# Moving 12 of the 1088 difference tiles of the distance stage from VectorE to ScalarE

## The edit

The time that the planner assumes for a ScalarE tile goes from 1.42 to 1.37. The same loop then gives ScalarE 3 more of the 272 tiles of each quarter, 504 in all instead of 492; VectorE makes 584 instead of 596. Nothing else is edited.

```diff
-ACT_TILE, DVE_TILE, DVE_MERGE = 1.42, 0.93, 1.70
+ACT_TILE, DVE_TILE, DVE_MERGE = 1.37, 0.93, 1.70
```

## The program it belongs to

```python
x = x + _L0_conv_ref(_ln_c(x), L0_conv_W)      # forward value: the negative L1 distance
...
P, ho, wo = _patches(x)                         # 3x3 patches, pad 1
Wc = W.reshape(F, -1)
Wch = Wc.reshape(F // CHUNK, CHUNK, K)
def chunk_fn(wc):
    return jnp.sum(jnp.abs(wc[None, :, :, None] - P[:, None, :, :]), axis=2)
neg_l1 = -jax.lax.map(chunk_fn, Wch)
```

## The kernel as it stood

| | before |
|---|---|
| time, median of 3 | 1145.81 us (1143.94 to 1146.1) |
| the profiled execution | 1144.64 us |
| its span, slowest core (core 3) | 1142.8 us |
| spans of all cores | 1136.6 to 1142.8 us |
| TensorE busy | 1087.1 us (95%) |
| VectorE busy | 902.1 us (79%) |
| ScalarE busy | 866.2 us (76%) |
| first ScalarE tile of the distance stage | 38.73 us |
| first use of the stage's sums (quarters of x) | 741.52 us |

### One profiled run, no edit

How to read it: one execution, slowest core, us unless ns; L and a number is a source line. 1 busy time by engine, 2 the same in 40 slices (tenths; PEclk the granted TensorE clock), 3 DMA queues, 4 the chain that set the end, 5 groups by cost and what they waited for, 6 DMA issues and landing times. The chain is left out here.

```text
span 1142.8 us, 28572 instructions; the slowest of 8 cores (1136.6 to 1142.8 us)
## 1 busy us (share of the span) xinstructions
PE 1087.1 (95%) x12897; PEld 593.7 (52%) x12897; DVE 902.1 (79%) x1113; ACT 866.2 (76%) x837; POOL 17.6 (2%) x124
## 2 busy tenths in 40 slices
PE   6999999999999999999999999959999999989896
PEld 4554556554554553545654545535655555545542
DVE  6999999899999999999999999734766666603311
ACT  5999999999999999999999999813656655500210
POOL 1000000000000000000000000000000000200010
PEclk8999999999999999999999999989999999989998
DMA  6000004000003100002200000099111101269996
GB/s 172 2 23 23 2 1 103 2 1 2 2 2 69 35 1 2 2 2 48 56 2 1 2 2 29 2 252 270 41 31 32 36 27 50 52 141 343 342 320 207
DMA packets 27139, 78.04 MB, mean 68 GB/s; under 512 B 4094, under 2 KB 13248, under 8 KB 24920
## 3 DMA queue, kind: packets, MB, share of 16 engines
q1 hardware_dynamic: 24922, 72.21, 21.7%
q10 hardware_dynamic: 1648, 3.20, 1.1%
q0 software_dynamic: 448, 0.80, 0.3%
HBM read 66.75 MB, written 9.44 MB: 67 GB/s over the span
## 5 line engine op out<-in xcount | busy, mean ns | idle before, releaser
L647 PE MATMUL a_acc<-a_diff,a_selectors 128*32 128x378 f32 (+3 forms) x8704 | 697.9, 480 | 15.3 <-ACT a_diff L421 9.5
L421 ACT ACTIVATE a_diff<-s_fp,a_neg 128x1512 f32<-128x1512 f32 (+2 forms) x388 | 550.9, 2458 | 6.4 <-PE a_acc L647 6.3
L647 PEld LDWEIGHTS a_acc<-a_diff,a_selectors 128*32 128x32 f32 x8704 | 371.8, 110 | 339.3 <-issue 206.6
L556 DVE TENSOR_SCALAR a_diff<-a_z,a_w 128x1458 f32<-128x1458 f32 (+2 forms) x532 | 493.8, 994 | 9.9 <-PE a_acc L647 9.0
L421 ACT ACTIVATE a_diff<-a_z,a_neg 128x1512 f32<-128x1512 f32 (+2 forms) x104 | 150.7, 1545 | 6.0 <-DVE a_z L266 4.2
L959 PEld LDWEIGHTS bm_gp<-h_hats,k_mat 128*128 128x128 bf16 x2048 | 92.6, 97 | 77.1 <-ACT h_gf L1052 37.5
L568 DVE SCALAR_TENSOR_TENSOR a_diff<-a_z,a_w,a_diff 128x1512 f32<-128x1512 f32 x64 | 114.5, 1789 | 0.7
L959 PE MATMUL bm_gp<-h_hats,k_mat 128*128 128x96 bf16 (+1 forms) x2048 | 112.2, 206 | 1.6 <-PEq L665 1.5
L1052 ACT ACTIVATE bm_gf<-bm_gp 128x384 f32<-128x384 f32 (+1 forms) x128 | 58.1, 496 | 46.7 <-PE bm_gp L959 46.5
L1020 DVE COPY h_gf<-bm_gp 128x384 f32<-128x384 f32 (+1 forms) x128 | 66.5, 561 | 32.8 <-PE bm_gp L959 32.6
L1020 DVE COPY bm_gf<-bm_gp 128x384 f32<-128x384 f32 (+1 forms) x128 | 66.8, 561 | 29.2 <-PE bm_gp L959 29.1
(11 more groups left out here) (227 smaller groups left out, 437.6 us busy)
## 6 DMA issues: line engine op xcount, KB each, us to landing
k_w1a<-in_w SPq DMA_DIRECT2D x10, 2048.0 KB, 21.2
a_cand<-in_mat SPq DMA_DIRECT2D x4, 2048.0 KB, 17.3
k_mat<-in_w SPq DMA_DIRECT2D x4, 2048.0 KB, 46.3
k_mat<-scratch_mat_parts SPq DMA_DIRECT2D x12, 512.0 KB, 30.4
scratch_mat_parts<-a_mpart SPq DMA_DIRECT2D x4, 768.0 KB, 7.3
scratch_utab<-h_gf SPq DMA_DIRECT2D x5, 576.0 KB, 10.4
bm_uc<-scratch_utab SPq DMA_DIRECT2D x5, 576.0 KB, 4.3
k_mat<-in_idft SPq DMA_DIRECT2D x2, 1274.0 KB
```

The lines of the kernel that those rows point to most:

```text
L421: act.activation(placed(n, g, t), image(t, source), ACT.Relu, bias=neg[:, t.j, t.tap, g:g + 1]).then_inc(act_tile, 1)
L556: dve.tensor_scalar(placed(n, g, t), image(t), scalar, None, ALU.max).then_inc(dve_tile, 1)
L647: mm = pe.matmul(to, selectors[:, t.j * PER_GROUP:(t.j + 1) * PER_GROUP], at, start=(n == 0), stop=(n == STEPS - 1), skip_group_check=True)
```

## Forecast, written ahead of the run

The prediction took ScalarE to set the pace over most of the distance stage, with TensorE close behind. Its terms, 16.8 - 8.3 - 1.5 = +7.0 us, gave 1152.8 us, range 1148.5 to 1157.5 us.

## Measured

Run time went up by 0.73%.

The changed kernel takes 1153.83 us, median of 4 executions, against 1144.88 us for the kernel before beside it. The ratio is 1.0073 with a 95% interval of 1.0056 to 1.0091, so it is slower by 6.4 to 10.4 us of 1145, 8.4 us at the ratio itself. Some executions ran slower at a lowered clock, among them one of the four of the changed kernel (1286.82 us); the medians of this document hold them, the ratios do not.

What follows compares the result with a forecast made beforehand.

Steps and rivals of the forecast that it cites:

- ScalarE as the pace-setter: Distance stage: ScalarE sets the pace over most of it, tiles every 1.44 us from SBUF, 1.39 us from PSUM.
- The cost of the 12 tiles: Distance stage: 3 more SBUF and 9 more PSUM tiles on ScalarE add 16.8 us of work.
- What ScalarE's idle time absorbed: First part of the distance stage: extra ScalarE work fills its waits for TensorE, taking off 8.3 us.
- The backlog at the end: End of the distance stage: TensorE's 4.5 us behind ScalarE's last tile shrink by 1 or 2, counted as 1.5 us.
- VectorE's relief: Distance stage: 11 us taken from VectorE, worth something only in the first part, where ScalarE still waits.
- The strongest way to the other side: Distance stage: TensorE's pace already sets ScalarE's 1.39 us spacing; about 1144 us; chances 0.05 faster, 0.10 within 0.2%.

## Review

### Why the prediction was right, and which terms were off

The main cause, stated outright: ScalarE's load set the pace of the distance stage before the change in its last two thirds, from about 274 us on, and the change added 12 tiles to ScalarE, 8 of them there. With 12 extra ScalarE instructions alone, each making a tile a second time, in the old order and with nothing taken from VectorE, the kernel took 1157.14 us against 1145.67. With the 12 tiles left out of ScalarE again, in the new order, it took 1142.97 us. The changed kernel took 1153.83 us. The load is thus both enough for the loss and needed for it.

**Where the loss lies.** ScalarE makes a copy of spectral values (line L403) at fixed places; the fourth comes at 274 us before. Counted from ScalarE's first tile and as the mean of eight cores, the changed kernel reached this copy 2.0 us sooner (255.3 against 257.3 us) and took 11.0 us more for the rest (478.2 against 467.1), 1.38 us for each of the 8 tiles added there. In the first part ScalarE's load did not set the time: leaving out 4 of its tiles there changed nothing in the kernel before (257.3 us) and nothing in the changed kernel (255.3 us). Taking VectorE's tiles away gave the 2.0 us. Only with 8 ScalarE tiles more there, in the kernel with 24 tiles moved, was the copy later than before (258.5 us), and with 4 more and no relief of VectorE by 0.8 us. From 175 to 275 us TensorE was shown busy for all 100 us, and 5.6 of the 8.2 us that ScalarE waited for TensorE's release of buffers lie there; that TensorE evens out the early differences is read from this and was not tested by itself.

**ScalarE as the pace-setter.** The prediction read this, for most of the stage, from runs of tiles without idle time, 1.39 us apart from PSUM and 1.44 us from SBUF. It held from 274 us on, and it allowed for an early part in which ScalarE still waits. A quarter of the stage (68 of its 272 steps) took 174.23 us before and 178.36 us after, 4.13 us for 3 tiles, 1.38 us each. The busy shares would not have told it: in 100 us of the steady part before (440 to 540 us), TensorE was busy 99.15, ScalarE 100.00 and VectorE 98.96 us. The Trainium skill, "Perfetto Trace Analysis", section "Identifying the Most-Contended Engine", warns that the busy share of the matmuls is not a good measure of how close TensorE is to its limit. The runs agree: a TensorE at 99.15% still had at least 174.23 - 170.96 = 3.3 us a quarter to gain, which came when 3 ScalarE tiles a quarter were left out.

**The cost of the 12 tiles.** The prediction had 3 x 1.44 + 9 x 1.39 = 16.8 us of work. The spacing held (1.389 us in the long run before, 1.392 after), and adding up what the traces show gives nearly the same: the stage grew by 9.1 us, ScalarE's waits for TensorE fell from 8.2 to 2.8 us (5.4), a wait of ScalarE for VectorE's row sums at about 95 us went from 1.4 us to nothing, and the wait at the end fell by 0.3. That is 16.2 us, so this term was right within 4%. The SBUF spacing also fits the Trainium skill, "ScalarE: Activation LUTs", section "What ACT_TABLE_LOAD costs": it gives (N + 335) / 1.2 ns for an activation of N values in each partition whose bias is read from a column with one value for each partition, and an overlap of about 93 ns back to back. An estimate by that page for ScalarE's mean tile of 1497 values is 1.53 us, and 1.43 us with the overlap; the trace has 1.44 us from SBUF, and 1.39 us from PSUM, slightly less than the estimate.

**What ScalarE's idle time absorbed.** Predicted: 8.3 us, all of its waits for TensorE in the stage. Measured: 5.4 us of those waits, and 1.4 us of the wait for VectorE, together 6.8 us. The prediction assumed that no wait would be left; 2.8 us were. This term was over-sized by 1.5 us.

**The backlog at the end.** TensorE summed on for 4.5 us after the last ScalarE tile, and the prediction took this for a backlog that a slower ScalarE would clear. Predicted: the time between ScalarE's last tile and TensorE's last sum shrinks by 1.5 us. Measured: ScalarE's wait for TensorE's last sums went from 4.60 to 4.28 us. This term was over-sized by 1.2 us. The step failed because these microseconds did not follow ScalarE's load: with 12 extra ScalarE tiles in the old order the wait stayed at 4.60 us, and with the changed deal it was 4.28 or 4.29 us whether ScalarE had 504 tiles or 492. So in these four kernels it goes with the deal, most likely with the order of tiles in the last steps. With 24 tiles moved and a third deal it was 3.44 us, and with 12 ScalarE tiles fewer, where TensorE is most likely the limit, it was 6.57 us, which fits a real backlog. Why each deal has its value was not tested.

Together the two account for 2.7 us and the work of the tiles for 0.6 us the other way: 7.0 us were forecast and 9.1 us came in the stage (for the kernel 8.95 us by the medians, 8.4 by the ratio). The predicted 1152.8 us stands beside 1153.83; a part of that closeness is luck, as the forecast started from 1145.81 us for the kernel before and the measurement beside it has 1144.88.

**VectorE's relief.** The prediction gave it worth only early in the stage. It held nearly: with ScalarE's tile count put back to 492 and VectorE left at 584, the kernel gained 0.22% (1142.97 us; stage 2.6 us shorter, 2.0 of them before the fourth copy), while a quarter in the steady part stayed at about 174.1 us. With ScalarE relieved by 12 tiles, taking 12 from VectorE too shortened the stage by 2.1 us and left a quarter at exactly 170.96 us. So 11 us taken from VectorE were worth 2 to 3 us, and 12 tiles put on ScalarE cost about 12 us of stage time (736.5 against 724.4 us with them alone). 12.2 less 2.6 is 9.6 us, near the 9.1 us of the change.

**The strongest way to the other side.** That was TensorE's pace hidden in ScalarE's overlapping records, with 1144 us. It fell twice: 12 more ScalarE instructions alone made the kernel 1.07% slower, and 12 fewer made it 0.54% faster. With these 12 fewer ScalarE's spacing is 1.408 us and a quarter takes 170.96 us, most likely TensorE's pace; in the kernel before they were 1.389 and 174.23. The doubt was fair all the same: the two quarters are only 2% apart.

### What to carry to other kernels

Where several engines are all near 99% busy, take the time per repeated unit (here a quarter, from two records of the same instruction) and compare it with what each engine needs for the unit; the engine whose need equals the period sets the pace, and moving work onto it cost its full time here once its idle time was used up (1.38 us a tile). Not all of its idle time was absorbed: 5.4 of 8.2 us of waits for TensorE. Do this for each part of a stage by itself: here the same change gained 2.0 us in the first 257 us and lost 11.0 us in the rest. Relief of an engine that isn't the limit turned mostly into waiting here, so price both sides of a move apart.

### What the runs showed that was not expected

The length of ScalarE's records grows along the stage while their spacing does not. In the kernel before the activations of 177 to 260 us have a median length of 1.52 us, and those of 600 to 730 us one of 3.43 us, both at a spacing near 1.4 us where they follow one another without idle time; the copy L403 grows from 1.04 us to 3.23 us. With 12 tiles fewer on ScalarE the late median is 1.93 us, in the changed kernel 3.76 us, and with 24 tiles moved 3.88 us. Load alone does not explain it, as with the 12 extra tiles in the old order it was again 3.43 us. The cause is not known; the practical point is that such a record must not be read as the cost of an instruction, and that an idle time shorter than the overlap doesn't show as idle.

The 12 extra ScalarE tiles that were made into a buffer nobody reads, in the old order, cost (178.89 - 174.23) / 3 = 1.55 us each in a steady quarter, more than the 1.38 us of the moved ones. They are all of the full size and each waits on a semaphore of the one before; whether either of these is the reason was not tested.
